# A graph network on one core: complement counts for more source tiles of the attention layer, four buffers of sums at the end of layer one, and earlier starts for the attention layer's first terms

**Trace summary.** The page is one execution under the profiler, slowest core; times in us unless marked ns, Lnnn a source line. Parts: engine busy times, 40 slices in busy tenths (PEclk is TensorE's granted clock), DMA queues, the critical chain, the costliest instruction groups (busy, mean ns, idle before and its releaser), DMA issues.

```text
span 1273.5 us, 40137 instructions
## 1 busy us (share of the span) xinstructions
PE 1156.5 (91%) x16724; PEld 1078.6 (85%) x16724; DVE 873.9 (69%) x2375; ACT 631.0 (50%) x1161; POOL 62.7 (5%) x113
## 2 busy tenths in 40 slices
PE   0588889888999999999999899499999999999996
PEld 0588888888999999999963799389989998998996
DVE  1899999996434443434551534689888988888887
ACT  0576776761000000000012402478898898888986
POOL 2000000000111111111000011000000000000000
PEclk9865555567999999999999699699999999999999
DMA  1544444430000000000000000000000000000000
GB/s 27 85 66 67 65 68 71 63 60 11 3 3 2 3 3 2 3 3 3 3 2 1 1 3 2 2 2 2 3 2 2 2 2 2 2 2 2 7 12 13
DMA packets 133768, 21.42 MB, mean 17 GB/s; under 512 B 133041, under 2 KB 133458, under 8 KB 133618
## 3 DMA queue, kind: packets, MB, share of 16 engines
q1 hardware_dynamic: 132190, 18.75, 9.8%
q10 hardware_dynamic: 1332, 0.33, 0.1%
q0 software_dynamic: 96, 0.16, 0.0%
HBM read 18.43 MB, written 0.80 MB: 15 GB/s over the span
## 4 chain that ended last, share of the span: by engine, by line
PE 69%; DVE 21%; issue 5%; ACT 3%; DMA 1%; SPq 1%; POOL 0%; DVEq 0%; ACTq 0%; POOLq 0%
PE bank L1795 31%; PE bank L1915 18%; PE bank L1911 9%; DVE ohk L998 7%; DVE ohp L1000 4%; PE bank L1740 3%; DVE raw L988 2%; PE bank L1732 1%; DVE Mr L1512 1%; PE bank L1977 1%; ACT Mr L909 1%; PE bank L1651 1%; PE bank L1906 1%; PE bank L1765 1%; DVE oht L958 1%
## 5 line engine op out<-in xcount | busy, mean ns | idle before, releaser
L1795 PE MATMUL bank<-GH,C 128*128 128x128 f16 x7100 | 397.9, 219 | 0.0
L1795 PEld LDWEIGHTS bank<-GH,C 128*128 128x128 f16 x7100 | 396.9, 98 | 0.1
L1915 PE MATMUL bank<-F,Mr 128*128 128x260 f16 (+1 forms) x2520 | 343.3, 268 | 6.3 <-DVE Mr L1512 4.7
L1915 PEld LDWEIGHTS bank<-F,Mr 128*128 128x128 f16 x2520 | 219.1, 98 | 30.2 <-DVE Mr L1512 5.6
L1512 DVE TENSOR_TENSOR Mr<-Mr,C 128x640 f16<-128x640 f16 x433 | 196.5, 486 | 47.1 <-ACT Mr L909 45.8
L754 ACT ACTIVATE plo<-bank 128x256 f32<-128x256 f32 (+1 forms) x84 | 30.1, 360 | 363.2 <-PE bank L1795 346.7
L1911 PE MATMUL bank<-FN,C 128*128 128x130 f16 x2260 | 209.8, 220 | 0.0
L1157 DVE TENSOR_TENSOR S<-bank,plo 128x256 f32<-128x256 f32 (+1 forms) x84 | 33.1, 394 | 211.5 <-ACT plo L754 211.4
L909 ACT ACTIVATE Mr<-eaT 128x640 f16<-128x640 f32 x218 | 164.9, 822 | 16.9 <-PE bank L1915 16.0
L1911 PEld LDWEIGHTS bank<-FN,C 128*128 128x128 f16 x2260 | 164.2, 98 | 9.5 <-DVE r L1420 0.5
L909 ACT ACTIVATE Mr<-cold,eaT 128x640 f16<-128x640 f32 x215 | 162.7, 824 | 19.2 <-PE bank L1915 18.3
(11 more groups left out here) (253 smaller groups left out, 1019.4 us busy)
## 6 DMA issues: line engine op xcount, KB each, us to landing
raw<-in_edges_dram SPq DMA_DIRECT2D x242, 68.0 KB, 2.1
xs<-in_x_dram SPq DMA_DIRECT2D x1, 800.0 KB, 4.4
out_dram<-xs SPq DMA_DIRECT2D x4, 160.0 KB
cold<-in_L_gnn_W_dram ACTq DMA_DIRECT2D x2, 64.0 KB
z<-in_L_gnn_att_src_dram SPq DMA_DIRECT2D x1, 128.0 KB, 2.7
z<-in_L_gnn_att_dst_dram SPq DMA_DIRECT2D x1, 128.0 KB, 3.1
out_dram<-xs SPq DMA_DIRECT2D x1, 128.0 KB
wts<-in_L_gnn_W_dram ACTq DMA_DIRECT2D x4, 16.0 KB
```

The lines of the kernel that those rows point to most:

```text
L1795: last = pe.matmul(bank[:, b, jj * 2 * D:(jj + 1) * 2 * D], C[:, t, (t0 + jj) * P:(t0 + jj + 1) * P], GH[:, par, t, :], start=t == 0 and j ...
L1915: return pe.matmul(bank[:, k, a_:z_], Mr[:, mi % RB, j * P:(j + 1) * P], F[:, t, a_:z_], start=start, stop=t == T - 1)
```

**Timings so far.**

- time, median of 3 runs (lowest, highest): 1274.06 us (1273.95, 1274.54)
- the profiled execution: time 1275.39 us, span 1273.5 us, granted TensorE clock 0.893 of full
- TensorE matmul busy: 1156.5 us (91%), 16,724 instructions
- TensorE weight load busy: 1078.6 us (85%)
- VectorE busy: 873.9 us (69%), 2,375 instructions
- ScalarE busy: 631.0 us (50%), 1,161 instructions
- GpSimd busy: 62.7 us (5%)

**Computes.**

```python
edge_index = jnp.stack([src, dst])
x = _layernorm(x + _L0_gnn_ref(x, src, dst), axis=-1)                 # 10 hops of normalised sums
x = _layernorm(x + _L1_gnn_ref(x, edge_index, edge_attr_32, ...), axis=-1)
x = _layernorm(x + _L2_gnn_ref(x, W, b, Wr, br, src, dst), axis=-1)   # 2 hops
x = _layernorm(x + _L3_gnn_ref(x, edge_index, W, att_src, att_dst, bias), axis=-1)
# L1: out = segment_sum(x[src] + (edge_attr @ We + be), dst) + x
#     h = relu(batchnorm(out @ W1 + b1)); return h @ W2 + b2
# L2: two times h = segment_sum((h * inv_sqrt)[src], dst) * inv_sqrt
#     return h @ W.T + b + feat @ Wr.T + br
# L3, for 4 heads, with one self loop added per node:
#     logits = leaky_relu(a_src[src] + a_dst[dst], 0.2)
#     alpha  = softmax of the logits over the edges into one dst
#     out    = segment_sum(x[src] * alpha, dst), mean over heads, + bias
```

**Change tried.** The set of source tiles whose mask VectorE makes alone, and the set of units that are apart, become tables by block. Counted over the loops, the apart units go from 48 to 113 of 500, and the masks that VectorE makes alone from 67 to 39. Nr gets a second buffer, in room that ident, ident16 and ones share. The take and the eviction of a block's sums move from before the masks t = 3 to before t = 4 of the next block, and the step `post` from 4 to 5. At layer one's end the sums get four buffers (V and xc), the moments of a block are issued ahead of the features of the block two earlier, and TensorE's last three downward products are issued within hop 11. At the end of layer two the transpose no longer waits for GpSimd's sums in xc. The self loops are added to C in seven pieces in layer two's last loop; the first nad, xw, their copy, the Sigmoid table load, and the first `scaled` and `high_f` are issued ahead of the branch on the flag.

```diff
-    RN = 1
+    RN = 2
+    STT_FIRST = (8, 18)
+    STT_LAST = (20,)
+    STT = ((9, 20), (8, 17), (8, 17), (8, 18), (8, 15, 20))
+    SPLIT_LAST = (1, 5, 16, 19, 22)
+    SPLIT = ((2, 13, 20, 22), (1, 4, 7, 10, 13, 16, 19, 22), (1, 4, 7, 10, 13, 16, 19, 22), (1, 4, 7, 10, 13, 16, 19, 22), (1, 7, 19))
...
         def by_act(h, b, t):
-            return t % 10 != 8 if h == H - 1 or b in (0, NG - 1) else t % 5 != 3
+            return t not in (STT_FIRST if (h, b) == (0, 0) else STT_LAST if h == H - 1 and b else STT[b])
...
         def apart(h, b, t):
-            return h < H - 1 and (b in (1, 2) and t % 4 == 0 and t < T - 1 or b == 3 and t % 7 == 0)
+            return (h, b) != (0, 0) and t in (SPLIT_LAST if h == H - 1 and b else SPLIT[b])
...
+        def sum2(b):
+            return (V if b % 4 < 2 else xc)[:, b % 2]
...
 # GpSimd, end of layer two
                 if b >= 2:
-                    pool.wait_ge(s_y, NB + b - 1)
+                    pool.wait_ge(s_m7, b - 1)
+                pool.tensor_copy(z[:, b % 2, 0:n, D:2 * D], xs[:, t0:t0 + n, :]).then_inc(s_zx, 1)
+                if b >= 2:
                     pool.wait_ge(s_xcu, m + 1)
-                pool.tensor_copy(z[:, b % 2, 0:n, D:2 * D], xs[:, t0:t0 + n, :]).then_inc(s_g, 1)
...
 # ScalarE
             for b in range(NB + 4):
...
+                if b == 8:
+                    copy_nad(0, pnad0)
             act.activation(small[0:1, 61:62], onesP[0:1, :], ACT.Exp)
             act.wait_ge(s_arg, 1)
             act.activation(ex[:], ex[:], ACT.Exp, scale=1.0 / XS).then_inc(s_exp, 1)
+            act.activation(small[0:1, 62:63], onesP[0:1, :], ACT.Sigmoid)
+            high_f(0, 0)
             act.wait_ge(s_flag3, 1)
...
-                            if t == 3 and blk:
+                            if t == 4 and blk:
                                 take((blk - 1) // NG, (blk - 1) % NG)
...
 # VectorE, end of layer one
+                if b >= 4:
+                    v.wait_ge(s_ap, b - 3)
+                v.tensor_tensor(sum2(b)[:, 0:n, :], bank[:, b, 0:n * D].rearrange("p (t d) -> p t d", d=D), xs[:, t0:t0 + n, :], ALU.add).then_inc(s_free, 1)
...
             for b in range(NB + 2):
-                if b >= 2:
-                    l1_features(b - 2)
                 if b < NB:
                     l1_moments(b)
                 if 1 <= b <= NB:
                     l1_scales(b - 1)
+                if b >= 2:
+                    l1_features(b - 2)
...
 # VectorE, last loop of layer two
                     v.tensor_tensor(z[:, b % 2, 0:n, 0:D], s_, cols(5, t0, n), ALU.mult).then_inc(s_o, 1)
+                    own = bass.AP(C[:].tensor, C[:].offset + t0 * (TP + P), [list(C[:].ap[0]), [TP + P, n], [1, P]])
+                    v.tensor_tensor(own, own, ident16[:, None, :].to_broadcast([P, n, P]), ALU.add).then_inc(s_self, 1)
...
-            own = bass.AP(C[:].tensor, C[:].offset, [list(C[:].ap[0]), [TP + P, T], [1, P]])
-            v.tensor_tensor(own, own, ident16[:, None, :].to_broadcast([P, T, P]), ALU.add).then_inc(s_self, 1)
...
-                    v.tensor_tensor(Nr[:, ni % RN], Mr[:, unit(h, b, t) % RB, :], C[:, t, b * NT * P:(b + 1) * NT * P], ALU.subtract).then_inc(s_N, 1)
+                    v.tensor_tensor(Nr[ni % RN], Mr[:, unit(h, b, t) % RB, :], C[:, t, b * NT * P:(b + 1) * NT * P], ALU.subtract).then_inc(s_N, 1)
...
 # TensorE
+            AHEAD = 4
+            def l1_down(b):
+                t0, n = BL[b]
+                pe.wait_ge(s_relu, b + 1)
+                for j in range(n):
+                    last = pe.matmul(bank[:, b, j * D:(j + 1) * D], eaT[0:S1, (t0 + j) * P:(t0 + j + 1) * P], w2[:], start=j == 0, stop=j == n - 1)
+                last.then_inc(s_y, 1)
...
             def arriving(kk, par):
...
                             products(b, par, at[b], BL[g][0] + BL[g][1])
                             at[b] = BL[g][0] + BL[g][1]
+                    if g + AHEAD < NB:
+                        l1_down(g + AHEAD)
...
 # l2_turn
-                pe.wait_ge(s_xc, 9 * NB + b + 1)
+                pe.wait_ge(s_zx, b + 1)
...
             l3_turn(NB - 3)
+            pe.wait_ge(s_whl, 1)
+            pe.wait_ge(s_own, 1)
+            for b in range(4):
+                scores(b)
+            nad(0, 0, pnad0)
+            xw(0, 0, 0)
             l3_turn(NB - 2)
             l3_turn(NB - 1)
+            for b in range(4, NB):
+                last = scores(b)
```

More of the change, by code:

```diff
@@ L103, in gnn_kernel @@
         eaT = sb("eaT", [P, TP], F32)
-        ones = sb("ones", [1, P], F32)
+        spare = sb("spare", [P, NG * P // 2], F32)
+        ones = spare[0:1, 0:P]
         first_f = eaT[0:1, 0:R]
-        ident = sb("ident", [P, P], F32)
-        ident16 = sb("ident16", [P, P], F16)
+        ident = spare[:, P:2 * P]
+        ident16 = spare[:, 2 * P:NG * P // 2].bitcast(F16)
         row64 = sb("row64", [S1, 1], F32)
@@ L182, in gnn_kernel @@
         Mr = sb("Mr", [P, RB, NG * P], F16)
-        Nr = sb("Nr", [P, RN, NG * P], F16)
+        Nr1 = sb("Nr1", [P, NG * P], F16)
+        Nr = (Nr1[:], spare[:].bitcast(F16))
         r1 = sb("r1", [P, NG, 2 * S1], F32)
@@ L221, in gb @@
             return v_ if dt == F16 else v_.bitcast(dt)
+        gb(P, F16)
+        g_zero = gb(512, F16)
         g_iota = gb(TP, F32)
         g_jid = gb(T, F32)
-        g_zero = gb(512, F16)
         g_ohd = gb(TP, F16)
@@ L260, in gnn_kernel @@
         pxw = pf[:, NG * P:NG * P + NT * S1].rearrange("p (t c) -> p t c", c=S1)
-        pas = bank[:, 7, 0:2 * H * T]
+        pas = bank[:, 0, 0:2 * H * T]
+        pnad0 = bank[:, 2:4].rearrange("p a b -> p (a b)")[:, 0:NG * P]
         s_first = sem("s_first")
@@ L463, in gnn_kernel @@
         s_own = sem("s_own")
+        s_zx = sem("s_zx")
         s_vx = sem("s_vx")
@@ L571, in _ @@
         def _(pool):
-            pool.memset(ones[:], 1.0).then_inc(s_ones, 1)
+            pool.memset(ones, 1.0).then_inc(s_ones, 1)
             pool.memset(onesP[:], 1.0).then_inc(s_ones, 1)
             pool.memset(one16[:], 1.0).then_inc(s_ones, 1)
-            pool.memset(ident[:], 0.0).then_inc(s_g, 1)
+            pool.memset(ident, 0.0).then_inc(s_g, 1)
             pool.memset(row64[:], 0.0).then_inc(s_g, 1)
@@ L578, in _ @@
             pool.wait_ge(s_g, 2)
-            pool.affine_select(out=ident[:], in_=ident[:], compare_op=ALU.not_equal, fill=1.0, base=0, pattern=[[-1, P]], channel_multiplier=1).then_inc(s_cst, 1)
+            pool.affine_select(out=ident, in_=ident, compare_op=ALU.not_equal, fill=1.0, base=0, pattern=[[-1, P]], channel_multiplier=1).then_inc(s_cst, 1)
             pool.wait_ge(s_cst, 2)
@@ L582, in _ @@
             pool.wait_ge(s_cst, 3)
-            pool.tensor_copy(ident16[:], ident[:]).then_inc(s_cst, 1)
+            pool.tensor_copy(ident16, ident).then_inc(s_cst, 1)
             pool.iota(wlo[:], pattern=[[W, 2]], base=0, channel_multiplier=2 * W, allow_small_or_imprecise_dtypes=True).then_inc(s_iota, 1)
@@ L812, in applied @@
                 for j in range(n):
-                    last = act.activation(xs[:, t0 + j, :], V[:, b % 2, j, :], ACT.Identity, bias=shift2(b)[:, j:j + 1], scale=inv2(b)[:, j:j + 1])
+                    last = act.activation(xs[:, t0 + j, :], sum2(b)[:, j, :], ACT.Identity, bias=shift2(b)[:, j:j + 1], scale=inv2(b)[:, j:j + 1])
                 last.then_inc(s_ap, 1)
@@ L843, in turned, with high_f, copy_nad @@
                 act.activation(xT[:, t0 * P:(t0 + n) * P], bank[:, b, 0:n * P], ACT.Copy).then_inc(s_xT, 1)
+            def high_f(h, g):
+                gi = h * NG + g
+                t0 = g * NT
+                act.wait_ge(s_vx, gi + 1)
+                if h:
+                    act.wait_ge(s_Mu, unit(h - 1, NG - 1, t0 + NT - 1) + 1)
+                act.activation(pairs_of(t0)[:, :, 0, :], Vx[gi % 2].rearrange("p t e c -> p (t e) c"), ACT.Copy, scale=1.0 / LO).then_inc(s_fhi, 1)
+            def copy_nad(blk, from_):
+                act.wait_ge(s_nad, blk + 1)
+                if blk >= 2:
+                    act.wait_ge(s_M, (blk - 1) * T)
+                act.activation(nadS[blk % 2], from_, ACT.Copy).then_inc(s_nads, 1)
             for b in range(NB + 4):
@@ L861, in _ @@
             with act.If(dense3 == 1):
[L862 to L870, removed]
                 def take(h, b):
@@ L890, in _ @@
                         blk = h * NG + b
-                        copy_nad(blk)
-                        if blk == 0:
-                            high_f(0, 0)
+                        if blk:
+                            copy_nad(blk, pnad)
+                        act.wait_ge(s_nads, blk + 1)
                         for t in range(T):
                             mi = unit(h, b, t)
-                            if t == 3 and blk:
+                            if t == 4 and blk:
                                 take((blk - 1) // NG, (blk - 1) % NG)
@@ L1331, in low_x @@
```

(94 more changed lines are left out.)

21 lines of the change are left out of this document (4 added, 17 removed).

**Effect.** The edit saved 1.7% of the run time.

The changed kernel takes 1252.99 us (median; 1252.17 to 1253.75) against 1274.17 us for the kernel before, run beside it. The ratio is 0.9832, with a 95% interval of 0.9818 to 0.9847, so 21.2 us less. The profiled execution has a span of 1251.9 us at a granted clock of 0.908.

A forecast was written before the change was run, and what follows sets the result against it. The prediction took TensorE to set the time from about 850 us. Savings of 14 us in the attention loop, 6 between layers two and three and 4.5 at layer one's end sum to 24.5 us: 1250 us, between 1243 and 1259.

The forecast's parts named there:

- The columns saved in the attention loop: Attention loop, TensorE: 65 more units apart save 17.6 us of columns, of which 14 us were counted on.
- have room for most of it: Attention loop: VectorE and ScalarE can take most of the added work, as ScalarE fitted 31 instructions into one window.
- a relief of VectorE: Attention loop: VectorE loses 28 masks of 877 ns for multiplies of about 486 ns, but gains 65 complements of 486 ns.
- Layer one's end: End of layer one: features come sooner and TensorE starts hop 11 earlier, partly at the low clock; 4.5 us.
- Between layers two and three: Self loops (1.68 us), Sigmoid table load (1.28 us), the copy and the wait for GpSimd leave the chain; 6 us.
- The strongest danger named, ScalarE's rate: Attention loop: ScalarE and VectorE's complements make masks late, TensorE waits, its clock falls; 1280 us, chance of slower 0.03.

**Why the prediction was right, and where its steps missed.**

**The main cause.** The kernel became 21.2 us faster by two parts of similar size: new sets in the attention loop that let TensorE do 65 more of 500 units in two thirds of the columns while VectorE hands 28 masks to ScalarE, and shorter gaps of TensorE at the ends of layers one and two. With the attention loop's two sets put back alone it took 1265.8 us; with both layer ends as before and only the attention loop changed, 1263.1 us; with everything 1253.0 us, against 1274.2 before. The loop bound by TensorE is the larger part by the timeline: 436.3 us before, 424.7 after.

**Total: 24.2 us less forecast (1250 us; the three terms sum to 24.5), 21.2 measured.** The time of 1253.0 us lies within 1243 to 1259. All three terms came out smaller than forecast; the stretch ahead of layer one's end, for which nothing was forecast, was 0.6 us shorter.

**The columns saved in the attention loop: forecast 14 of 17.6 us, measured 11.6.** That 65 more units apart save five times 130 columns each at full clock was right: TensorE's busy time in the loop fell by 16.9 us. What failed is the step that ScalarE and VectorE "have room for most of it". It was read from two windows of 20 us. In one of them VectorE and ScalarE had 2.2 and 2.8 us left; in the other ScalarE was busy for 19.63 us while TensorE stayed at 20.00. But in the changed kernel TensorE's idle time in the loop rose from 4.6 to 9.5 us, mostly at the starts of blocks, where VectorE's eviction must free a bank while the first masks are also wanted (5.1 us in 15 waits for the eviction, none of which the kernel before had). Moving the eviction one mask earlier changed nothing (1253.3 us): the wait went over to the masks. Halving the width of ScalarE's steps, which leaves out half of each, with all else the same, gave 1242.3 us and idle time of 2.5 us. So ScalarE's steps, by their rate or their length, took back what was missing. Eight steps in a row took 5.87 us, some 0.72 us each (5.87 less the last one's 0.82, through seven), and the change gave ScalarE 28 more of them:

```profile
954.31 5.87 ACT L925 ACTIVATE Mr<-eaT 128x640 f16<-128x640 f32 x8 [0.53 <-PE bank L1956]
```

**The set of masks that VectorE makes alone was priced as a relief of VectorE, and without it most of the gain in the loop is missing.** The prediction took the complements (Mr less C, which a unit apart needs) as what brings the time, and the 28 masks only as a smaller load for VectorE. With the 113 units apart but the old set of 67 masks left to VectorE the kernel took 1262.0 us, 9.0 more than as changed, and the loop 434.2 us, only 3.1 us less than the 437.2 us it took with both old sets. So the complements bring most of their gain only with the new set of masks. The new set of masks without the complements was not run; it leaves TensorE's products as they are, so it can bring at most the 6.1 us for which TensorE stood idle in the loop with both old sets. Why the old set costs so much is shown in part: ahead of the eviction that frees a bank it has VectorE make a mask alone (0.80 us) where the new set has a multiply (0.40 us), and TensorE's wait there was 0.79 us in place of 0.40. Whether the number of the masks or their places does it was not told apart; VectorE's share of the loop was about the same in both (393 of 434 us, 384 of 426). A mask made alone takes 877 ns, reading 32-bit and 16-bit values, against 486 ns for the multiply, whose operands are all of 16 bits. The Trainium skill, on the page "VectorE: DVE Perf Modes", section "What auto-detection actually checks", says that VectorE takes two elements a cycle from one read port if every tensor is of 16 bits with a step of one; the two durations here agree with that, though the two instructions differ in kind too. For ScalarE the Trainium skill, on the page "Vector Engine (DVE) Microarchitecture Reference", section "Measured stream behaviour on trn2", gives 0.833 ns a column and about 98 ns an instruction; from these comes an estimate of 631 ns for 640 columns. The slope agrees (819 ns for 640 columns and 558 for 320 make 0.816 ns a column), but the spacing here was 720 ns, and the measurement decides.

**Layer one's end: forecast 4.5 us, measured 3.9.** The features were to come sooner and hop 11 to start earlier, in part at the low clock. TensorE began hop 11 at 709.0 us in place of 717.5 and did the last three downward products within it, partly at the low clock (0.50 in the window from 710 us before, 0.62 after). The mechanism was right. The placing of those products turned out not to matter: with all seven ahead of hop 11 the stretch took 31.07 us in place of 31.22, against 35.16 before. What is left as the source of the gain is the four buffers and the new order on VectorE; the two were not separated.

**Between layers two and three: forecast 6 us, measured 5.4, for partly wrong reasons.** The prediction let the Sigmoid table load (1.28 us) and the self loops (1.68 us) leave the chain of waits that ended last. The self loops left it. But in the chain of the changed kernel the table load is still there, and the copy of the scores follows TensorE:

```profile
807.36 0.44 PE bank L1908 x10
807.83 0.38 DVE asad L1375
...
811.61 1.28 ACT L890
```

From the next to last transpose of layer three to the copy of the scores it took 4.55 us before (809.99 to 814.54) and 4.88 after (802.95 to 807.83): score products and the first nad (the values from which ScalarE makes its steps) took the self loops' place. What was really gained is 3.2 us from that copy to the first `high_f` (the fp16 high part of F; 8.45 us before, 5.27 after), since nad, its copy and the first products for F were done ahead, and 2.5 us between the fourth bank of hop 11 and that transpose (73.59 us before, 71.12 after). For the latter the prediction named the wait for GpSimd, which the chain of the kernel before does have. That its removal brought the 2.5 us is not shown: with all seven downward products ahead of hop 11, and no such wait either, TensorE stood still at the same place for 3.54 us with no cause in the profile, and 2.4 us were lost again. So that share stays open.

**The strongest danger named, ScalarE's rate, was real but smaller.** It was said to make TensorE wait in most blocks. It did (15 waits for the eviction are listed between 850 and 1230 us), and ScalarE's steps cost 9.7 us of the loop by the run with half steps; but the clock stayed at 1.00 in all of the loop, and the loop was never near a loss.

**What to carry to other kernels.**

When three engines share a loop and one of them sets its time, price a shift of work by what each engine has left at the tightest place of a block, where an eviction and the first masks want it at once, and not by its mean over a window. A cheap way to find the next limit is to halve one engine's instructions and keep everything else: here that said 9.7 us, while moving the eviction by one mask changed nothing. And judge two coupled settings together, places and numbers alike: the new complements with the old set of masks brought 3.1 us of the 12.5 that both new sets bring.

**What the runs showed that was not expected.**

- An idle time of TensorE moved without loss between two causes: with the eviction before or behind the fourth mask the weight loads waited 10.9 or 11.4 us, and the times were 1253.3 and 1253.0 us.
- At the end of layer two TensorE stood still for 2.71 us (before), 0.32 us (after) and 3.54 us (with seven downward products ahead of hop 11); the two long ones have no wait that the profile shows. Builds that differ only in the attention loop agree with each other there (2.45 us beside the 2.71, 0.18 to 0.58 us beside the 0.32), so it goes with the build and is not scatter. The stretch from the fourth bank of hop 11 to the first masked product grew by 2.4 us between the run with 0.32 us and the one with 3.54, so a difference of 0.2% in this kernel can come from there alone.
